# Stage one of a two-layer graph network: the weights' payload exchanged in place by VectorE, and made blocks handled one step later by ScalarE, TensorE and SyncE

## The chip, the cores and the metric

One core of one Trainium2 chip. The metric is the device time of one launch in microseconds (us); the kernel before takes 4022.61 us, the median of 3 runs (4020.82 to 4023.14). The engines are TensorE (PE, its weight loads PEld), VectorE (DVE), ScalarE (ACT), GpSimd (POOL) and SyncE (SP, which issues most DMAs). Each runs its own instructions in order, and they meet at semaphores.

## The reference

12,500 nodes of 32 features, 200,000 edges sorted by `dst`. Two layers, each `x = layernorm(x + layer(x))`:

```
layer 0:  out[src[e]] += x[dst[e]] * weight[e]
layer 1:  h = relu(edge_attr_8 @ w1) ; w = h @ w2            # per edge, 4 blocks of 8x8
          out[dst[e]] += tensor_product(x[src[e]], edge_attr_4[e], w[e])
```

Layer 0 gathers by `dst`, the sorted index, and sums by `src`, which is in no order. The change lies wholly in layer 0 ("stage one").

## The kernel before

Edges are cut into 392 blocks of 512 (128 partitions x `T` = 4). Stage one treats them in two ways.

**The 328 ordinary blocks** (`NA`). A *made* block `a` is built from the sorted side: SP loads a window of 128 rows of x (`window`), DVE writes a one-hot matrix `oh_b` in bf16 (`one_hot`, L1323, 128x512), PE transposes it (`one_hot_turn`, L991), ACT copies it out of PSUM (`one_hot_out`, L789), PE multiplies it with the window (`pick`, L1000), ACT scales by the edge weights (`send`, L796), and SP stores it to a table in HBM (`store`, L557). PE's and ACT's `make(a)` do the first half for block a and the second half for block a-1; SP's `feed(a)` loads the window of a+2 and stores a-1. There are two buffers of `oh_b`, so `one_hot(a)` waits for the transposes of block a-2. Blocks are made in six groups (`SIZES` = 32, 44, 60, 64, 64, 64). The edges of a group are also sorted by `src` on DVE (a bitonic network of min and max, L1338 and L1340, on a 128x256 tile of keys, with transposes on PE between its halves, `fold`, L1013).

**Steps.** The main loop runs over steps i = 0 to 327, on every engine in its own order. In step i, POOL gathers block i in sorted order from the table, four indirect DMAs of 128 rows (`pull`, L682), at most four blocks ahead of the sums (`SLOTS` = 4). ACT (every second or third step, `one_hots`, L816 and L822) or DVE (L1412) has written a one-hot over 256 targets, PE multiplies (`scatter`, L1031), and DVE adds the sums into `big` at a base that it loads into a register (`add_rows`, L1432). While group g is summed, group g+1 is made: step i makes blocks `made(i)` to `made(i+1)-1`, two in some steps of groups 0 and 1, one in most others, none in the last four steps of a group and none from step 260 on. The first gather of a group waits until the group is sorted and all its blocks are stored.

DVE's step is: `add_rows(i-1)`, `one_hot` of the step's made blocks, `one_hots(i+1)` if ACT doesn't make them, pieces of an unrelated split of the edge attributes (L1311, L1314, which wait for ACT's L774 and L777), then the sort operations that a planner has put into step i (`sorts`). ACT's step is `one_hots(i+1)`, `make` of the same step's blocks, pieces of the split, `payload(i)`. PE's step is `scatter(i)`, the folds, `make` of the same step's blocks.

**The 64 hybrid blocks** (`HB`), edges of the first three windows of nodes, are sorted too, in one tile of 128x256 keys, but with their weights as a payload. The planner spreads this sort over steps 41 to 194, and the blocks are summed in steps 197 to 324. One exchange (`hsort.exchange`, 113 of them) reads keys and payload of one buffer and writes the other: DVE compares (L1475), takes min and max (L1476, L1477); ACT copies the whole payload tile, 128x256, to the other buffer (`payload`, L844); DVE then overwrites each half where the comparison holds (L1480, L1481), after waiting for ACT's copy. `payload(i)` is the last thing in ACT's step i, so it stands behind `make` of step i, which needs the `oh_b` that DVE wrote in step i.

Stage two (from about 1915 us) sweeps the 392 blocks for layer 1; the change doesn't touch it.

Of the kernel before, what the change touches and what calls it, by code (L numbers as in the profile page):

```python
# [7 lines left out]
BF16 = mybir.dt.bfloat16  # L8
I32 = mybir.dt.int32
ALU = mybir.AluOpType  # L10
# [15 lines left out]
WIN = P  # L26
SLOTS = 4
RING = 8
PRIME = 6
EPS = 1e-5  # L30
PAD = 1.7014118346046923e38
# [227 lines left out]
def gnn_kernel(nc, x, src, dst, first, weight, sh, es, w1, w2, out):  # L259
# [8 lines left out]
    with ctx:  # L268
# [34 lines left out]
        w1k = sb("w1k", [KROWS, HID], BF16)  # L303
        w2s = sb("w2s", [P, 2, HID])
        keyf = sb("keyf", [P, 2, T])
        oh_b = sb("oh_b", [P, 2, T, WIN], BF16)
        oht = sb("oht", [P, 2, T, P])
        oh = sb("oh", [P, 2, T, WIN])
        same = sb("same", [P, SLOTS, T, P])
# [33 lines left out]
        def early(cols):  # L343
# [2 lines left out]
        oh0 = [early(T * WIN0), early(T * WIN0), same[:, :, :, :].rearrange("p q t n -> p (q t n)")[:, 0:T * WIN0],  # L346
               hT[:, :, :, :].rearrange("p b c n -> p (b c n)")[:, 0:T * WIN0]]
        oh0 = [v.rearrange("p (t n) -> p t n", t=T) for v in oh0]
        sq0 = same[:, :, :, :].rearrange("p q t n -> p (q t n)")[:, T * WIN0:2 * T * WIN0].rearrange("p (t n) -> p t n", t=T)
        keys2 = [early(COLS) for _ in range(2)]  # L350
        ids = early(COLS).bitcast(I32)
# [13 lines left out]
        def late(cols):  # L365
            spare[0] += cols
            return x1[:, spare[0] - cols:spare[0]]
        hkeys = [late(COLS) for _ in range(2)]
        hwgt = [late(COLS) for _ in range(2)]
        hmask = late(P)  # L370
        hdst = late(COLS)
        hrel = late(COLS)
# [28 lines left out]
        s_one, s_oneps, s_onet, s_pick, s_sent = map(sem, ("s_one", "s_oneps", "s_onet", "s_pick", "s_sent"))  # L401
        s_built, s_built2, s_rel, s_oh0a, s_sq0 = map(sem, ("s_built", "s_built2", "s_rel", "s_oh0a", "s_sq0"))
        s_sort, s_fold, s_oh0, s_acc0, s_added0 = map(sem, ("s_sort", "s_fold", "s_oh0", "s_acc0", "s_added0"))
        s_hx, s_hxs, s_hid, s_hbuilt, s_hsort, s_hfold, s_hcopy, s_hmask = map(
            sem, ("s_hx", "s_hxs", "s_hid", "s_hbuilt", "s_hsort", "s_hfold", "s_hcopy", "s_hmask"))
        s_hrow, s_hone, s_hpick, s_hturn, s_hmps, s_hmsg = map(
            sem, ("s_hrow", "s_hone", "s_hpick", "s_hturn", "s_hmps", "s_hmsg"))
        s_stored = [sem(f"s_stored{q}") for q in range(SLOTS)]
# [97 lines left out]
        def _(eng):  # L506
# [65 lines left out]
                if a == 2:  # L572
                    weights_in()
            for i in range(NA):
                for a in range(made(i), made(i + 1)):
                    feed(a)
                for n in pieces(i):
                    split_io(n % U, n // U)
            for q in range(SLOTS):
                eng.wait_ge(s_stored[q], 16 * slot_uses(NA, q))  # L580
            eng.wait_ge(s_added0, NSB)
# [187 lines left out]
        def _(eng):  # L769
# [65 lines left out]
                eng.wait_ge(s_hxs, 2)  # L835
                nc.scalar.activation(hxs[:, :, 1, :], hx, ACT.Copy).then_inc(s_hxs, 1)

            def payload(i):

                for n in HNAMES:  # L840
                    if HSTEP[n] == i and is_exchange(n):
                        b = hfrom(n)
                        eng.wait_ge(s_hsort, HPOS[n])
                        nc.scalar.activation(hwgt[1 - b], hwgt[b], ACT.Copy).then_inc(s_hcopy, 1)  # L844

            def hturn_out(h):

                eng.wait_ge(s_hpick, h + 1)
# [4 lines left out]
            def hsend(h):  # L853

                eng.wait_ge(s_hmps, h + 1)
                if h > 0:
                    eng.wait_ge(s_acc0, order_h(h - 1) + 1)
                for t in range(T):
                    at = hcolumn(h, t)
                    last = nc.scalar.activation(hmsg[:, t, :], hmsg_ps[:, t, :], ACT.Copy,  # L860
                                                scale=hwgt[hfrom("split")][:, at:at + 1])
                last.then_inc(s_hmsg, 1)

            eng.wait_ge(s_w, 16)
# [4 lines left out]
            for i in range(NA):  # L869
                if i + 1 < NA and by_scalar(i + 1):  # L870
                    one_hots(i + 1)
                if i in HTAKES:
                    hsend(HTAKES.index(i))
                if i + 1 in HTAKES:
                    hturn_out(HTAKES.index(i + 1))
                for a in range(made(i), made(i + 1)):
                    make(a)
                for n in pieces(i):
                    split(n % U, n // U)
                if i == SIZES[0] + 4:  # L880
                    pieces_of_x()
                payload(i)

            def comb_out(n, s, k):
                eng.wait_ge(L[n]["comb_ps"], after(s))
# [97 lines left out]
        def _(eng):  # L983
            eng.wait_ge(s_const, CONSTS)

            def one_hot_turn(a):
                eng.wait_ge(s_one, a + 1)
                if a >= 2:
                    eng.wait_ge(s_onet, bank_use(a))
                for t in range(T):  # L990
                    last = nc.tensor.transpose(turn_ps[bank(a)][:, t, :], oh_b[:, a % 2, t, :], identb[:, :])  # L991
                last.then_inc(s_oneps, 1)

            def pick(a):
# [53 lines left out]
            def hfold(i):  # L1048

                for k in range(9, 16):  # L1050
                    for way in ("in", "back"):
                        if HSTEP.get((way, k)) == i:
                            b = hfrom((way, k))
                            eng.wait_ge(s_hsort, HPOS[(way, k)])
                            eng.wait_ge(s_onet, lone)
                            eng.wait_ge(s_sent, lone)
                            for c in range(2):
                                nc.tensor.transpose(hkey_ps[:, c * P:(c + 1) * P], hkeys[b][:, c * P:(c + 1) * P], ident[:, :])
                                last = nc.tensor.transpose(hpay_ps[:, c * P:(c + 1) * P], hwgt[b][:, c * P:(c + 1) * P],
                                                           ident[:, :])  # L1060
                            last.then_inc(s_hfold, 1)
                if HSTEP["lowest"] == i:
                    eng.wait_ge(s_hsort, HPOS["lowest"])
                    nc.tensor.transpose(hkey_ps[0:HB, 0:P], hsrc[:, 0:P:2], ident[:, :]).then_inc(s_hfold, 1)
                if HSTEP["rel"] == i:
                    eng.wait_ge(s_hsort, HPOS["rel"])
                    nc.tensor.transpose(hpay_ps[:, 0:HB], hlow[0:HB, :].to_broadcast([HB, P]), ident[0:HB, 0:HB])\
                        .then_inc(s_hfold, 1)
# [43 lines left out]
            for i in range(NA):  # L1112
                scatter(i)
                g = group_of(i)
                if g + 1 < GROUPS:
                    fold(g + 1, i - BEGIN[g])
                hfold(i)
                if i in HTAKES:
                    hjoin(HTAKES.index(i))
                if i + 1 in HTAKES:  # L1120
                    hpick(HTAKES.index(i + 1))
                if i + 2 in HTAKES:
                    hrows(HTAKES.index(i + 2))
                for a in range(made(i), made(i + 1)):
                    make(a)
                if i in HTAKES:
                    hscatter(HTAKES.index(i))
                if i == NA - 2:
                    eng.wait_ge(s_step, 9)
                    nc.tensor.matmul(fold_ps[0][0:1, 0:1], ext[:, 4:5], onescol[:, :], start=True, stop=True)\  # L1130
                        .then_inc(s_flagps, 1)
# [114 lines left out]
        def _(eng):  # L1246
# [71 lines left out]
                V.tensor_copy(keyf[:, k % 2, :], ids[:, bass.ds(s * T, T)]).then_inc(L[n]["keyf"], 1)  # L1318

            def one_hot(a):  # L1320
                if a >= 2:
                    eng.wait_ge(s_oneps, a - 1)
                V.tensor_tensor(oh_b[:, a % 2, :, :], spread(iota_sb[:, :], 1, T),  # L1323
                                spread(rel[:, (HB + a) * T:(HB + a + 1) * T], 2, WIN), ALU.is_equal).then_inc(s_one, 1)

            def sort(g, task):
# [135 lines left out]
            def hsort(task):  # L1462
# [6 lines left out]
                def exchange(name, d):  # L1469
                    b = hfrom(name)  # L1470
                    keys_in, keys_out = hhalves(hkeys[b], d), hhalves(hkeys[1 - b], d)
                    pay_in, pay_out = hhalves(hwgt[b], d), hhalves(hwgt[1 - b], d)
                    bits = lambda v: v.rearrange("p (n x) -> p n x", x=1 << d)
                    eng.wait_ge(s_hsort, HPOS[name])
                    V.tensor_tensor(bits(hmask), keys_in[:, :, 0, :], keys_in[:, :, 1, :], ALU.is_gt).then_inc(s_hmask, 1)  # L1475
                    V.tensor_tensor(keys_out[:, :, 0, :], keys_in[:, :, 0, :], keys_in[:, :, 1, :], ALU.min)  # L1476
                    V.tensor_tensor(keys_out[:, :, 1, :], keys_in[:, :, 0, :], keys_in[:, :, 1, :], ALU.max)  # L1477
                    eng.wait_ge(s_hmask, HCOPY[name] + 1)
                    eng.wait_ge(s_hcopy, HCOPY[name] + 1)
                    V.copy_predicated(pay_out[:, :, 0, :], bits(mask), pay_in[:, :, 1, :])  # L1480
                    V.copy_predicated(pay_out[:, :, 1, :], bits(mask), pay_in[:, :, 0, :]).then_inc(s_hsort, 1)  # L1481

                if now("build"):
                    V.tensor_copy(hwgt[0], wgt[:, 0:HB * T])
                    V.tensor_scalar(hsrc_i, dst_i[:, 0:HB * T], low_mask, 1 << 30, ALU.bitwise_and, ALU.bitwise_or)\
                        .then_inc(s_hbuilt, 1)
                    eng.wait_ge(s_hbuilt, 1)
# [19 lines left out]
                for k in range(9, 16):  # L1507
                    if now(("in", k)):
                        b = hfrom(("in", k))
                        eng.wait_ge(s_hfold, HFOLD[("in", k)] + 1)  # L1510
                        V.tensor_copy(hwgt[b], hpay_ps[:, 0:COLS])
                        V.tensor_tensor(hkeys[b].rearrange("p (c n) -> p c n", c=2),
                                        hkey_ps[:, 0:COLS].rearrange("p (c n) -> p c n", c=2),
                                        spread(signs[:, k - 9, :], 1, 2), ALU.mult).then_inc(s_hsort, 1)
# [3 lines left out]
                    if now(("back", k)):  # L1518
                        b = hfrom(("back", k))
                        eng.wait_ge(s_hfold, HFOLD[("back", k)] + 1)  # L1520
                        V.tensor_copy(hwgt[b], hpay_ps[:, 0:COLS])
                        V.tensor_copy(hkeys[b], hkey_ps[:, 0:COLS]).then_inc(s_hsort, 1)
                    for d in range(7, -1, -1):
                        if now(("row", k, d)):
# [362 lines left out]
```

## Time and profile before

| what | value |
|---|---|
| median of 3 runs | 4022.61 us |
| the profiled execution, its own time | 4024.6 us |
| its span, first to last instruction | 4022.9 us |
| busy share PE, DVE, ACT, POOL | 80%, 77%, 65%, 69% |
| POOL's gathers of stage one | 1312, 1296.1 us busy, from 107.9 to 1912.3 us |
| ACT's payload copies L844 | 113, 48.2 us busy |
| DVE waiting for them at L1480 | 166.1 us, 74 times |

Busy time is summed per engine, and overlapping instructions are merged; "idle before" is the time in which an engine had nothing running before an instruction, with the event that ended it. A wait that is marked "issue" is time in which the engine waited for nothing that the profile shows (its own sequencer). The stages share the span unevenly: stage one is the first 1915 us.

### The profile page before, as it was taken

Reading aid. Unit: us, or ns where it says so; the run is one execution under the profiler, and the core shown is the slowest. Engines: PE = TensorE matmul, PEld = TensorE weight load, DVE = VectorE, ACT = ScalarE, POOL = GpSimd, SP = SyncE. Lnnn points to the kernel's source line nnn. Section 1 sums busy time; section 2 is a strip of 40 time slices with the busy share of each in tenths; the row PEclk is TensorE's granted clock in tenths of the full one; section 3 lists DMA queues with packets and bytes.
Section 4 is the critical chain, followed back from the end, with each engine's and each line's share of the span. In section 5 each row is a group of like instructions: output and inputs, shape, how many; then the busy total and the mean of one; then the engine's idle time right before and its main releaser. Section 6 shows DMA issues by size and latency. Waiting matters only on the chain. (4 is left out here: it accounts for less than half of the span.)

```text
span 4022.9 us, 76340 instructions
## 1 busy us (share of the span) xinstructions
PE 3206.4 (80%) x18827; PEld 2373.1 (59%) x18827; DVE 3095.5 (77%) x6807; ACT 2603.9 (65%) x7907; POOL 2794.6 (69%) x2915
## 2 busy tenths in 40 slices
PE   7676766765767988777698888888888888888887
PEld 6555544543445765443666666666666666666666
DVE  6677777666767877776488888888888888888885
ACT  5554445444454554443288888888888888888883
POOL 0767667667677777777377777777777777777771
PEclk9999999999998555666599999999999999999996
DMA  2111111111111221111111111111111111111110
GB/s 71 37 40 36 41 34 39 36 37 35 35 38 37 41 41 36 24 26 24 61 29 28 28 28 28 28 28 28 28 28 28 28 28 28 28 28 28 28 28 21
DMA packets 230922, 132.66 MB, mean 33 GB/s; under 512 B 106208, under 2 KB 222120, under 8 KB 230584
## 3 DMA queue, kind: packets, MB, share of 16 engines
q0 software_dynamic: 92160, 47.37, 9.1%
q1 hardware_dynamic: 138552, 82.92, 7.3%
q8 instruction: 79, 1.29, 0.1%
q14 instruction: 131, 1.07, 0.1%
HBM read 95.69 MB, written 34.34 MB: 32 GB/s over the span
## 5 line engine op out<-in xcount | busy, mean ns | idle before, releaser
L695 POOL DMA_INDIRECT gat<-nodes,gidx x1568 | 1482.1, 945 | 486.3 <-issue 419.9
L682 POOL DMA_INDIRECT gat<-msgs,sh_sb x1312 | 1296.1, 988 | 610.1 <-issue 367.5
L1170 PE MATMUL ps_w<-w2s,hT 128*128 128x256 f32 x6272 | 1424.9, 380 | 0.0
L1170 PEld LDWEIGHTS ps_w<-w2s,hT 128*128 128x128 f32 x6272 | 1195.1, 191 | 202.5 <-issue 0.8
L1687 DVE TENSOR_REDUCE red<-prod 128x192 f32<-128x1536 f32 x392 | 682.8, 1742 | 0.2
L1000 PE MATMUL ps_w<-xwin,oht 128*128 128x32 f32 x2624 | 603.6, 394 | 10.9 <-ACT comb L796 7.2
L1000 PEld LDWEIGHTS ps_w<-xwin,oht 128*128 128x128 f32 x2624 | 592.1, 330 | 14.8 <-issue 13.3
L894 ACT ACTIVATE hT<-ps_h 128x512 f32<-128x512 f32 x784 | 425.7, 594 | 252.9 <-PE ps_h L1159 228.3
L914 ACT ACTIVATE junk<-iota_sb,nrel 128x128 f32<-128x128 f32 x1568 | 496.8, 392 | 0.1
L796 ACT ACTIVATE comb<-ps_w,wgt 128x32 f32<-128x32 f32 x1312 | 269.9, 289 | 288.4 <-PE ps_w L1000 288.1
L991 PE MATMUL ps_w<-identb,oh_b 128*128 128x128 bf16 x1312 | 200.2, 308 | 309.9 <-DVE oh_b L1323 307.3
L789 ACT ACTIVATE oht<-ps_w 128x512 f32<-128x512 bf16 x328 | 196.4, 599 | 363.6 <-PE ps_w L991 360.4
L905 ACT ACTIVATE coef<-gat,sh_sb 128x32 f32<-128x32 f32 x1568 | 417.2, 344 | 0.0
L991 PEld LDWEIGHTS ps_w<-identb,oh_b 128*128 128x128 bf16 x1312 | 137.7, 145 | 452.6 <-DVE oh_b L1323 424.0
L1675 DVE TENSOR_TENSOR prod<-ps_w,coef 128x768 f32<-128x768 f32 x392 | 373.2, 952 | 0.3
L1681 DVE TENSOR_TENSOR prod<-ps_w,coef 128x768 f32<-128x768 f32 x392 | 371.7, 948 | 0.0
L1653 DVE TENSOR_TENSOR vv<-gat,sh_sb 128x192 f32<-128x192 f32 x196 | 70.8, 361 | 321.2 <-issue 291.3
L919 ACT ACTIVATE oh<-junk,onescol 128x512 f32<-128x512 f32 x392 | 282.9, 722 | 18.1 <-PE ps_a L1181 1.4
L1181 PE MATMUL ps_a<-oh,msg 128*32 128x128 f32 x1568 | 84.2, 284 | 246.6 <-DVE big L1710 242.1
L1159 PE MATMUL ps_h<-hs,w1k 72*128 72x512 bf16 x784 | 238.6, 386 | 21.6 <-DMA hs<-es_split 21.3
L1323 DVE TENSOR_TENSOR oh_b<-iota_sb,rel 128x512 bf16<-128x512 f32 x328 | 220.4, 685 | 25.1 <-PE ps_w L991 16.9
L1181 PEld LDWEIGHTS ps_a<-oh,msg 128*32 128x32 f32 x1568 | 35.2, 108 | 320.8 <-DVE msg L1700 250.3
(183 smaller groups left out, 3852.3 us busy)
## 6 DMA issues: line engine op xcount, KB each, us to landing
hs<-es_split SPq DMA_DIRECT2D x294, 96.0 KB
gat<-nodes,gidx POOLq DMA_INDIRECT x1568, 2.4
msgs<-comb SPq DMA_DIRECT2D x328, 64.0 KB
gat<-msgs,sh_sb POOLq DMA_INDIRECT x1312
es_split<-es_b SPq DMA_DIRECT2D x147, 64.0 KB
es_sb<-es SPq DMA_DIRECT2D x49, 128.0 KB
xwin<-x SPq DMA_DIRECT2D x328, 16.0 KB
sh_sb<-sh SPq DMA_DIRECT2D x8, 392.0 KB, 5.6
```

The lines of the kernel that those rows point to most:

```text
L682: nc.gpsimd.indirect_dma_start(out=gat[:, q, t, :], out_offset=None, in_=msgs[g], in_offset=bass.IndirectOffsetOnAxis(ap=pull_i[g % 2][:, ...
L695: nc.gpsimd.indirect_dma_start(out=gat[:, q, t, :], out_offset=None, in_=table, in_offset=bass.IndirectOffsetOnAxis(ap=gidx[:, q, t:t + 1] ...
L894: nc.scalar.activation(hT[:, k % 2, c, :], ps_h[:, c, :], ACT.Relu, scale=(2.0 / BASIS) ** 0.5).then_inc(L[1][f"ht{c}"], 1)
L905: last = nc.scalar.activation(coef[:, k % 2, 2:6, t * MUL:(t + 1) * MUL], gat[:, q, t, :].rearrange("p (u c) -> p c u", c=4), ACT.Identity ...
L914: last = nc.scalar.activation(sq[:, t, :], iota_sb[:, :], ACT.Square, bias=nrel[:, bass.ds(s * T + t, 1)])
L919: nc.scalar.activation(oh[:, k % 2, :, :], sq[:, :, :], ACT.Relu, scale=-1.0, bias=onescol[:, :])\
L991: last = nc.tensor.transpose(turn_ps[bank(a)][:, t, :], oh_b[:, a % 2, t, :], identb[:, :])
L1000: last = nc.tensor.matmul(pick_ps[bank(a)][:, t, :], oht[:, a % 2, t, :], xwin[:, a % SLOTS, :], start=True, stop=True)
L1170: last = nc.tensor.matmul(ps_w[:, at, t % 2 * HID:(t % 2 + 1) * HID], hT[:, k % 2, c, t * P:(t + 1) * P], w2s[:, c, :], start=(c == 0), st ...
L1675: V.tensor_tensor(prod[:, 3:6, :, :, :], spread(weights_at(k)[:, 3, :, :, :], 1, 3), coefs_at(k, 3, 6), ALU.mult)
L1681: V.tensor_tensor(prod[:, 0:3, :, :, :], weights_at(k)[:, 0:3, :, :, :], coefs_at(k, 0, 3), ALU.mult).then_inc(L[1]["pv"], 1)
L1687: V.tensor_reduce(red[:, k % 2 * T:(k % 2 + 1) * T, 0:6, :].rearrange("p t c w -> p c t w"), prod[:, :, :, :, :], AX_X, ALU.add)\
```

## The change

1. The payload `hwgt` is one buffer, exchanged in place by DVE. It saves the lower half in a new tile `hkept` with a copy of 128x128, overwrites the lower half from the upper one, and then the upper from `hkept`. ACT's `payload` is gone; two semaphores are replaced by one, `s_hkept`, on which DVE waits for itself.
2. PE, ACT and SP handle in step i the blocks that DVE made in step i-1; on ACT and SP the pieces of the split now come ahead of them.
3. `oh_b` has four buffers (`ONES`), laid into the unused second half of `hT`; `one_hot(a)` waits for the transposes of a-4.

```
+ONES = 4
-        oh_b = sb("oh_b", [P, 2, T, WIN], BF16)
+        oh_b = hT[:, :, :, :].rearrange("p b c n -> p (b c n)")[:, T * WIN0:2 * T * WIN0].bitcast(BF16)\
+            .rearrange("p (q t n) -> p q t n", q=ONES, t=T)
-        hwgt = [late(COLS) for _ in range(2)]
+        hwgt = late(COLS)
+        hkept = late(P)
 # SyncE
             for i in range(NA):
-                for a in range(made(i), made(i + 1)):
-                    feed(a)
                 for n in pieces(i):
                     split_io(n % U, n // U)
+                for a in range(made(max(i - 1, 0)), made(i)):
+                    feed(a)
 # ScalarE
-            def payload(i):
-                for n in HNAMES:
-                    if HSTEP[n] == i and is_exchange(n):
-                        b = hfrom(n)
-                        eng.wait_ge(s_hsort, HPOS[n])
-                        nc.scalar.activation(hwgt[1 - b], hwgt[b], ACT.Copy).then_inc(s_hcopy, 1)
...
-                for a in range(made(i), made(i + 1)):
-                    make(a)
                 for n in pieces(i):
                     split(n % U, n // U)
+                for a in range(made(max(i - 1, 0)), made(i)):
+                    make(a)
                 if i == SIZES[0] + 4:
                     pieces_of_x()
-                payload(i)
 # TensorE
-                for a in range(made(i), made(i + 1)):
+                for a in range(made(max(i - 1, 0)), made(i)):
                     make(a)
 # VectorE
             def one_hot(a):
-                if a >= 2:
-                    eng.wait_ge(s_oneps, a - 1)
+                if a >= ONES:
+                    eng.wait_ge(s_oneps, a - ONES + 1)
...
-                    V.tensor_tensor(bits(hmask), keys_in[:, :, 0, :], keys_in[:, :, 1, :], ALU.is_gt).then_inc(s_hmask, 1)
+                    V.tensor_tensor(bits(hmask), keys_in[:, :, 0, :], keys_in[:, :, 1, :], ALU.is_gt)
+                    V.tensor_copy(bits(hkept), pay[:, :, 0, :]).then_inc(s_hkept, 1)
                     V.tensor_tensor(keys_out[:, :, 0, :], keys_in[:, :, 0, :], keys_in[:, :, 1, :], ALU.min)
+                    eng.wait_ge(s_hkept, 2 * HCOPY[name] + 1)
+                    V.copy_predicated(pay[:, :, 0, :], bits(mask), pay[:, :, 1, :]).then_inc(s_hkept, 1)
                     V.tensor_tensor(keys_out[:, :, 1, :], keys_in[:, :, 0, :], keys_in[:, :, 1, :], ALU.max)
-                    eng.wait_ge(s_hmask, HCOPY[name] + 1)
-                    eng.wait_ge(s_hcopy, HCOPY[name] + 1)
-                    V.copy_predicated(pay_out[:, :, 0, :], bits(mask), pay_in[:, :, 1, :])
-                    V.copy_predicated(pay_out[:, :, 1, :], bits(mask), pay_in[:, :, 0, :]).then_inc(s_hsort, 1)
+                    eng.wait_ge(s_hkept, 2 * HCOPY[name] + 2)
+                    V.copy_predicated(pay[:, :, 1, :], bits(mask), bits(hkept)).then_inc(s_hsort, 1)
```

The planner's costs and its assignment of work to steps are not changed.

## Rows read from the trace of the kernel before

**Rows 1.** Busy time by stretch: us from the start, length, each engine's busy us (instructions), clock.
```profile
107.00:366.00 259.00, 177.09 (x1051) 135.34 (x1051) 191.31 (x578) 132.75 (x392) 179.14 (x180) 1.00 0.19 37
366.00:560.00 194.00, 143.02 (x839) 108.51 (x839) 139.88 (x427) 99.65 (x307) 125.03 (x124) 1.00 0.20 41
560.00:800.00 240.00, 147.53 (x880) 105.47 (x881) 171.81 (x595) 113.26 (x334) 167.18 (x165) 1.00 0.18 35
800.00:1250.00 450.00, 290.56 (x1713) 205.25 (x1716) 311.99 (x1096) 215.66 (x634) 320.56 (x321) 1.00 0.19 37
...
1600.00:1912.00 312.00, 236.19 (x1471) 122.47 (x1469) 227.57 (x584) 125.20 (x340) 236.38 (x249) 0.65 0.14 24
```

**Rows 2.** Waits of POOL, 107 to 1250 us: total us, times, longest.
```profile
POOL gat L682 <- issue: 214.8, 705, 0.3
...
POOL gat L682 <- PE ps_d L1031: 73.2, 45, 4.2
POOL gat L682 <- PE ps_a L1031: 55.9, 36, 4.5
POOL gat L682 <- DVE spans L1405: 4.6, 1, 4.6
```

**Rows 3.** Waits of POOL, 1250 to 1912 us.
```profile
POOL gat L682 <- issue: 152.7, 501, 0.3
```

**Rows 4.** Waits of DVE, 107 to 366 us.
```profile
DVE es_sb L1311 <- ACT es_b L774: 11.6, 5, 5.0
DVE big L1432 <- PE ps_a L1031: 7.2, 2, 6.2
DVE big L1432 <- PE ps_d L1031: 6.0, 6, 1.2
```

**Rows 5.** Waits of DVE, 366 to 560 us.
```profile
DVE x L1480 <- ACT x L844: 19.7, 7, 4.3
DVE big L1432 <- PE ps_a L1031: 3.8, 4, 1.0
```

**Rows 6.** Waits of DVE, 560 to 800 us.
```profile
DVE x L1480 <- ACT x L844: 44.2, 21, 4.0
...
DVE es_b L1314 <- ACT es_b L777: 5.8, 2, 4.7
```

**Rows 7.** Waits of DVE, 800 to 1250 us.
```profile
DVE x L1480 <- ACT x L844: 102.3, 46, 5.6
...
DVE es_sb L1311 <- ACT es_b L774: 10.7, 4, 3.5
```

**Rows 8.** All engines in order of time, 835 to 837 us: start, length, instruction.
```profile
836.63 0.44 ACT L844 ACTIVATE x<-x 128x256 f32<-128x256 f32 x1
...
837.17 0.30 DVE L1480 COPY_PREDICATED x<-x 128x128 f32<-128x128 int32 x1 [5.29 <-ACT x L844]
```

**Rows 9.** Waits of PE, 107 to 1250 us.
```profile
PE ps_w L991 <- DVE oh_b L1323: 285.0, 128, 6.3
```

**Rows 10.** Exchange compares L1475 alone, by stretch: DVE busy us (instructions).
```profile
366.00:560.00 194.00, 1.97 (x7) 1.00 0.20 41
560.00:800.00 240.00, 10.85 (x38) 1.00 0.18 35
800.00:1250.00 450.00, 19.20 (x68) 1.00 0.19 37
```

**Rows 11.** DVE in order of time, 843 to 844 us.
```profile
843.32 0.28 DVE L1340 TENSOR_TENSOR sh_sb<-sh_sb 128x128 f32<-128x128 f32 x1
843.64 0.29 DVE L1338 TENSOR_TENSOR sh_sb<-sh_sb 128x128 f32<-128x128 f32 x1
843.85 0.28 DVE L1340 TENSOR_TENSOR sh_sb<-sh_sb 128x128 f32<-128x128 f32 x1
```

**Rows 12.** SyncE's last store of the group of steps 136 to 199.
```profile
906.62 0.33 SPq L557 DMA_DIRECT2D msgs<-comb  x1
```

**Rows 13.** POOL at the first gather of that group.
```profile
909.39 1.05 POOL L682 DMA_INDIRECT gat<-msgs,sh_sb  x1 [1.34 <-DMA msgs<-comb]
```

More of the change, by code:

```diff
@@ L403, in gnn_kernel @@
         s_sort, s_fold, s_oh0, s_acc0, s_added0 = map(sem, ("s_sort", "s_fold", "s_oh0", "s_acc0", "s_added0"))
-        s_hx, s_hxs, s_hid, s_hbuilt, s_hsort, s_hfold, s_hcopy, s_hmask = map(
-            sem, ("s_hx", "s_hxs", "s_hid", "s_hbuilt", "s_hsort", "s_hfold", "s_hcopy", "s_hmask"))
+        s_hx, s_hxs, s_hid, s_hbuilt, s_hsort, s_hfold, s_hkept = map(
+            sem, ("s_hx", "s_hxs", "s_hid", "s_hbuilt", "s_hsort", "s_hfold", "s_hkept"))
         s_hrow, s_hone, s_hpick, s_hturn, s_hmps, s_hmsg = map(
@@ L860, in hsend @@
                     last = nc.scalar.activation(hmsg[:, t, :], hmsg_ps[:, t, :], ACT.Copy,
-                                                scale=hwgt[hfrom("split")][:, at:at + 1])
+                                                scale=hwgt[:, at:at + 1])
                 last.then_inc(s_hmsg, 1)
@@ L990, in one_hot_turn @@
                 for t in range(T):
-                    last = nc.tensor.transpose(turn_ps[bank(a)][:, t, :], oh_b[:, a % 2, t, :], identb[:, :])
+                    last = nc.tensor.transpose(turn_ps[bank(a)][:, t, :], oh_b[:, a % ONES, t, :], identb[:, :])
                 last.then_inc(s_oneps, 1)
@@ L1058, in hfold @@
                                 nc.tensor.transpose(hkey_ps[:, c * P:(c + 1) * P], hkeys[b][:, c * P:(c + 1) * P], ident[:, :])
-                                last = nc.tensor.transpose(hpay_ps[:, c * P:(c + 1) * P], hwgt[b][:, c * P:(c + 1) * P],
+                                last = nc.tensor.transpose(hpay_ps[:, c * P:(c + 1) * P], hwgt[:, c * P:(c + 1) * P],
                                                            ident[:, :])
@@ L1320, in one_hot @@
             def one_hot(a):
-                if a >= 2:
-                    eng.wait_ge(s_oneps, a - 1)
-                V.tensor_tensor(oh_b[:, a % 2, :, :], spread(iota_sb[:, :], 1, T),
+                if a >= ONES:
+                    eng.wait_ge(s_oneps, a - ONES + 1)
+                V.tensor_tensor(oh_b[:, a % ONES, :, :], spread(iota_sb[:, :], 1, T),
                                 spread(rel[:, (HB + a) * T:(HB + a + 1) * T], 2, WIN), ALU.is_equal).then_inc(s_one, 1)
@@ L1471, in exchange @@
                     keys_in, keys_out = hhalves(hkeys[b], d), hhalves(hkeys[1 - b], d)
-                    pay_in, pay_out = hhalves(hwgt[b], d), hhalves(hwgt[1 - b], d)
+                    pay = hhalves(hwgt, d)
                     bits = lambda v: v.rearrange("p (n x) -> p n x", x=1 << d)
                     eng.wait_ge(s_hsort, HPOS[name])
-                    V.tensor_tensor(bits(hmask), keys_in[:, :, 0, :], keys_in[:, :, 1, :], ALU.is_gt).then_inc(s_hmask, 1)
+                    V.tensor_tensor(bits(hmask), keys_in[:, :, 0, :], keys_in[:, :, 1, :], ALU.is_gt)
+                    V.tensor_copy(bits(hkept), pay[:, :, 0, :]).then_inc(s_hkept, 1)
                     V.tensor_tensor(keys_out[:, :, 0, :], keys_in[:, :, 0, :], keys_in[:, :, 1, :], ALU.min)
+                    eng.wait_ge(s_hkept, 2 * HCOPY[name] + 1)
+                    V.copy_predicated(pay[:, :, 0, :], bits(mask), pay[:, :, 1, :]).then_inc(s_hkept, 1)
                     V.tensor_tensor(keys_out[:, :, 1, :], keys_in[:, :, 0, :], keys_in[:, :, 1, :], ALU.max)
-                    eng.wait_ge(s_hmask, HCOPY[name] + 1)
-                    eng.wait_ge(s_hcopy, HCOPY[name] + 1)
-                    V.copy_predicated(pay_out[:, :, 0, :], bits(mask), pay_in[:, :, 1, :])
-                    V.copy_predicated(pay_out[:, :, 1, :], bits(mask), pay_in[:, :, 0, :]).then_inc(s_hsort, 1)
+                    eng.wait_ge(s_hkept, 2 * HCOPY[name] + 2)
+                    V.copy_predicated(pay[:, :, 1, :], bits(mask), bits(hkept)).then_inc(s_hsort, 1)
                 if now("build"):
-                    V.tensor_copy(hwgt[0], wgt[:, 0:HB * T])
+                    V.tensor_copy(hwgt, wgt[:, 0:HB * T])
                     V.tensor_scalar(hsrc_i, dst_i[:, 0:HB * T], low_mask, 1 << 30, ALU.bitwise_and, ALU.bitwise_or)\
@@ L1510, in hsort @@
                         eng.wait_ge(s_hfold, HFOLD[("in", k)] + 1)
-                        V.tensor_copy(hwgt[b], hpay_ps[:, 0:COLS])
+                        V.tensor_copy(hwgt, hpay_ps[:, 0:COLS])
                         V.tensor_tensor(hkeys[b].rearrange("p (c n) -> p c n", c=2),
@@ L1520, in hsort @@
                         eng.wait_ge(s_hfold, HFOLD[("back", k)] + 1)
-                        V.tensor_copy(hwgt[b], hpay_ps[:, 0:COLS])
+                        V.tensor_copy(hwgt, hpay_ps[:, 0:COLS])
                         V.tensor_copy(hkeys[b], hkey_ps[:, 0:COLS]).then_inc(s_hsort, 1)
```

## The prediction

> **What bounds the kernel now.** I read the busy slices first (they show two stages, with the change in the first), then the busy time by stretch, then the waits of each engine in the same stretches, and last the order of time where a wait was long. In stage one the reader is to see that POOL's gathers are the only work that sets the end wherever they run without a gap, and that they do so only in the later part. Four gathers make a step, and each is followed by 0.30 us of issue. From 1600 to 1912 us [rows 1] that is 236.4 + 249 x 0.30 = 311.1 of 312 us: POOL is never kept waiting, and from 1250 us on its waits are issue time of at most 0.3 us [rows 3]. So what happens before 1250 us moves the end of stage one one for one, and what happens after it moves nothing until it exceeds the slack of the gathers.
>
> Before 1250 us POOL does wait, for the sums of four blocks earlier: 73.2 + 55.9 us in 81 waits [rows 2], of which 81 x 0.30 is issue, so 104.8 us, and 4.6 us once for the end of a sort: 109 us. That is the most that any change on the other engines can give in stage one. The sums are late because DVE is late, and DVE is late because it waits for ACT: at L1480 for 19.7, 44.2 and 102.3 us in the three stretches with exchanges [rows 5 to 7], 166 us in all. In the wait of 5.29 us [rows 8] ACT's copy itself takes 0.44 us; the rest is ACT's step ahead of it, `make`, which needs PE, which needs DVE's `oh_b` of the same step. PE waits 285.0 us for exactly that one-hot [rows 9]. So each step is one closed chain, DVE to PE to ACT to DVE, while every engine has idle time.
>
> **The change part by part.**
> *The payload.* ACT's copy and the wait for it go: up to 166 us of DVE's time, and 113 x 0.43 us of ACT's, which is off the path. In its place DVE has one more instruction of 128x128 per exchange. No copy of this shape from SBUF to SBUF stands in the trace. DVE's neighbours of 128x128 start 0.21 us apart when none waits for the one before, and 0.32 us when it does (843.64 to 843.85, 843.32 to 843.64) [rows 11]. The new exchange has six instructions for five. Its waits are on instructions that lie two back, which are over by the time (start 0.20, length 0.28, over at 0.48; the waiting one is due at 0.6), so I take one pitch, 0.20 us, more. Ends: nothing, if the copy is as good as hidden; and all six 0.32 us apart, 1.92 against 1.00 us, so 0.92 us more. By count of exchanges [rows 10] my value is 7 x 0.20 = 1.4, 38 x 0.20 = 7.6 and 68 x 0.20 = 13.6 us.
>
> *One step late, four buffers.* PE, ACT and SP find `oh_b` ready. PE's 285 us go; they were idle time of an engine that is busy 291 of 450 us [rows 1], and worth something only as the second half of the chain: without this part, DVE would next wait at L1432 for sums that stand behind `make` on PE. Four buffers let DVE be two steps ahead without waiting. Every DMA is issued as often as before. On SP the pieces of the split now stand ahead of the stores; SP waits there for DMAs that were waited for in the same queue before, so I take 0. What it costs: the last block of each group is stored one step later, and the group's first gather is behind it. At step 136 the store is issued at 906.62 and POOL, waiting for it, starts at 909.39, so landing takes 2.8 us [rows 12, 13], and POOL was held 1.3 us. Where gathers are the bound, the sums lag the gather by less than two steps and there are four steps between last block and first gather, so the delay hides. Where DVE is the bound (up to step 76) the ring of four is full and it shows: I take 5 us at each of steps 32 and 76 (ends 0, and a full step of 5.7 us each).
>
> *The sum*, by stretch: the larger of what POOL needs without waits and what DVE needs without waits. POOL, busy plus 0.30 us for each gather [rows 1]: 179.1 + 54.0 = 233.1; 125.0 + 37.2 = 162.2; 167.2 + 49.5 = 216.7; 320.6 + 96.3 = 416.9. DVE, length of the stretch less its waits for others [rows 4 to 7] plus the new copies: 259 - 24.8 = 234.2; 194 - 23.5 + 1.4 = 171.9; 240 - 50.0 + 7.6 = 197.6; 450 - 113.0 + 13.6 = 350.6. The larger ones: 234.2 + 171.9 + 216.7 + 416.9 = 1039.7 of 1143 us, a gain of 103.3. From it come off: 6 us, as half of DVE's 11.6 us for the split stays in the stretch where DVE and POOL are level; 10 us for the two boundaries; and 9 us, as steps are uneven and I leave a sixth of POOL's present waits in the two last stretches (23.3 + 33.1 = 56.4 us). Gain 78 us. After that the step is bound by POOL, at about 5.2 us where it is 5.7 now. In PE's and ACT's place nothing is late next: ACT is busy 216 of 450 us. The profiled execution's own 4024.6 us becomes 3946.6; it stands 2.0 us above the median, so 3945 us for the median.
>
> With the upper end for the exchange, DVE needs 170.5 + 6.4 in the second stretch and 190.0 + 35.0 = 225.0 in the third, over POOL's 216.7: 5 + 8 us less gain. With nothing for it, 1.4 us more.
>
> **The rivals.**
> (A) *The chain closes again one link on.* DVE's wait moves from L1480 to L1432 (sums) and L1311 or L1314 (ACT's split), since PE still has scatter, fold and one or two blocks in one queue. For: DVE waits there already, 7.2 + 6.0 and 11.6 us in a stretch without exchanges [rows 4], where two blocks fall in every other step. Against: PE's idle 285 us. If half of the gain from the sum goes this way, 52 us stay: less the same boundaries 42 us, 3981 us.
> (B) *The new copy and the gathers shut each other out.* If each of the 113 copies keeps a gather from running for the copy's length, at most 0.29 us as its neighbours [rows 11], POOL's steps grow by 33 us where they are the bound: 3945 + 33 = 3978 us. For: a gather takes 320.56 / 321 = 1.00 us beside the sorts and 236.38 / 249 = 0.95 us where none runs [rows 1]. Against: that is 0.05 us per gather with all of DVE's present work beside it. The Trainium skill (SBUF — State Buffer, Who interferes with whom) has it as an exclusive lock: a VectorE copy in its two-port mode and GpSimd's descriptor generation use one port pair, and the second to come is fully blocked. By that rule (B) would be certain; the rows can neither show nor refute it, having no such copy.
> (C) *Slower: the late store.* POOL pays a whole step at each of the five group boundaries, 5 x 5.7 = 28 us. It decides if DVE's time at L1480 was slack, that is if the removed wait is found in full in front of L1432 and POOL gets less than 28 us back. For: POOL was held by the store once already [rows 13]. Against: POOL's waits end with PE's sums, 105 us, and these follow DVE. With nothing back, 4023 + 28 = 4051 us.
> (D) *No difference*: the wait moves in full, the late store hides: 4023 us. It needs PE to be the bound at 65% busy.
>
> **How the numbers follow.** Forecast 64% (3945 us), (A) 17%, (B) 9%, (C) 6%, (D) 4%. The range reaches down to the full sum with no deduction, 4022.6 - 103.3 = 3919, a little lower for POOL's ceiling of 109, 3915; and up past (A) and (B) to 3995, a gain of 28. Below lies 3%, above some 15%. What this kernel's runs can tell from no change is about 0.2%, 8 us: faster 90%, same 4%, slower 6%.
>
> **What would show it.** In the profile after, (1) L844 gone and no wait of DVE in the exchange over 0.1 us; (2) PE's wait for `oh_b` at L991 down from 285 to below 60 us; (3) POOL's waits for L1031 down from 105 to about 25 us, most of it before step 76; (4) the last gather of stage one at about 1835 us instead of 1912.3, and stage two as long as before; (5) gathers not above 1.01 us each beside the sorts: 1.05 or more would be (B). A gather group that waits for the store at steps 136, 200 or 264 would speak for (C); long waits at L1432 for (A). I am wrong if POOL waits as long as before, or if its gathers grow.

## The result and the profile after

The changed kernel takes 3950.05 us, the median of 4 runs (3947.05 to 3951.52), beside 4022.85 us for the kernel before: ratio 0.9819, 95% interval 0.9802 to 0.9836. It was measured again beside the last experiments: 3947.65 us, ratio 0.9818 (0.9801 to 0.9834). The profiled execution has a span of 3949.8 us, 73.1 us less.

POOL's gathers of stage one now run from 107.0 to 1836.1 us, where they ended at 1912.3: 76.2 us less. Stage two took 3 us more in this execution (3949.8 - 1836.1 = 2113.7 us, before 4022.9 - 1912.3 = 2110.6).

Waits of POOL in the changed kernel, 107 to 1250 us (total us, times, longest), the answer to [rows 2]; the 99.9 us lie ahead of the first gather:

```profile
POOL gat L685 <- issue: 249.1, 816, 0.5
POOL gat L685 <- DVE sh_sb L1356: 99.9, 1, 99.9
POOL gat L685 <- PE ps_a L1025: 13.5, 19, 1.8
POOL gat L685 <- DMA msgs<-comb: 8.0, 2, 7.7
POOL gat L685 <- PE ps_d L1025: 7.6, 9, 1.8
POOL gat L685 <- DVE spans L1399: 6.9, 1, 6.9
```

The reader is to see that the 129.1 us of waits for PE's sums have become 21.1 us, of which 28 x 0.30 is issue, and that what is left besides stands at two group boundaries: 6.9 us for the end of a sort (step 32) and 7.7 us for the last store (step 76).

Waits of DVE in the same stretch, in answer to [rows 4 to 7]:

```profile
DVE big L1426 <- issue: 92.6, 141, 1.3
DVE sh_sb L1364 <- PE ps_h L1007: 45.1, 14, 4.5
DVE big L1426 <- PE ps_a L1025: 32.6, 17, 6.2
DVE big L1426 <- PE ps_d L1025: 13.7, 12, 3.6
DVE sh_sb L1372 <- PE ps_h L1007: 13.6, 10, 3.4
```

The exchange has no wait. DVE now waits for PE's folds and sums, 105 us in these four rows of PE, and POOL doesn't wait for it: those are waits of an engine that has time.

Busy time by stretch, cut where the same blocks are gathered as in [rows 1] (us from the start, length, PE, PEld, DVE, ACT, POOL, clock):

```profile
107.00:351.00 244.00, 179.36 (x1072) 137.93 (x1073) 193.26 (x587) 134.22 (x401) 180.47 (x183) 1.00 0.21 41
351.00:527.00 176.00, 139.60 (x826) 109.22 (x824) 142.59 (x442) 94.38 (x293) 120.85 (x122) 1.00 0.21 42
527.00:747.00 220.00, 148.50 (x905) 109.20 (x905) 178.67 (x640) 102.30 (x301) 169.46 (x164) 0.86 0.20 40
747.00:1174.00 427.00, 286.53 (x1709) 210.27 (x1709) 321.36 (x1159) 196.26 (x569) 329.13 (x322) 0.50 0.20 38
1524.00:1836.00 312.00, 232.75 (x1438) 118.67 (x1438) 223.55 (x573) 120.23 (x328) 236.18 (x249) 0.64 0.14 24
```

Lengths 259, 194, 240 and 450 us became 244, 176, 220 and 427. The last stretch is 312 us in both. A gather takes 329.13 / 322 = 1.02 us in the fourth stretch, where it took 1.00. What stands behind that mean is read under `e5` and `e6` below.

The new exchange, DVE in order of time:

```profile
844.47 0.28 DVE L1469 TENSOR_TENSOR x<-x 128x128 f32<-128x128 f32 x1
844.67 0.22 DVE L1470 COPY x<-x 128x128 f32<-128x128 f32 x1
844.81 0.28 DVE L1471 TENSOR_TENSOR x<-x 128x128 f32<-128x128 f32 x1
845.01 0.29 DVE L1473 COPY_PREDICATED x<-x 128x128 f32<-128x128 int32 x1
845.21 0.29 DVE L1474 TENSOR_TENSOR x<-x 128x128 f32<-128x128 f32 x1
845.41 0.29 DVE L1476 COPY_PREDICATED x<-x 128x128 f32<-128x128 int32 x1
```

The instruction behind the copy starts 0.14 us after it; the others of this exchange start 0.20 us apart, also L1473 and L1476, which wait for one two back.

### The profile page after: what moved, and what is told of

It reads as the page before. It is cut to its first block and busy times, and to the rows that moved or that the text cites. A ratio compares the mean times of both kernels' runs of the same rounds, so it can differ in the third digit from the quotient of the medians.

```text
span 3949.8 us, 76227 instructions
## 1 busy us (share of the span) xinstructions
PE 3190.1 (81%) x18827; PEld 2372.5 (60%) x18827; DVE 3113.3 (79%) x6920; ACT 2565.3 (65%) x7794; POOL 2803.9 (71%) x2915
## 5 line engine op out<-in xcount | busy, mean ns | idle before, releaser
L685 POOL DMA_INDIRECT gat<-msgs,sh_sb x1312 | 1303.5, 994 | 526.5 <-issue 388.1
L994 PEld LDWEIGHTS ps_w<-xwin,oht 128*128 128x128 f32 x2624 | 584.0, 325 | 25.5 <-ACT oht L792 13.1
L1153 PE MATMUL ps_h<-hs,w1k 72*128 72x512 bf16 x784 | 239.0, 387 | 21.5 <-DMA hs<-es_split 21.3
L1317 DVE TENSOR_TENSOR hT<-iota_sb,rel 128x512 bf16<-128x512 f32 x328 | 220.6, 687 | 24.4 <-PE ps_w L985 12.1
L985 PEld LDWEIGHTS ps_w<-identb,hT 128*128 128x128 bf16 x1312 | 145.6, 147 | 134.3 <-issue 93.7
L985 PE MATMUL ps_w<-identb,hT 128*128 128x128 bf16 x1312 | 199.7, 306 | 19.2 <-DVE hT L1317 17.8
```

The lines of the kernel that those rows point to most:

```text
L685: nc.gpsimd.indirect_dma_start(out=gat[:, q, t, :], out_offset=None, in_=msgs[g], in_offset=bass.IndirectOffsetOnAxis(ap=pull_i[g % 2][:, ...
L994: last = nc.tensor.matmul(pick_ps[bank(a)][:, t, :], oht[:, a % 2, t, :], xwin[:, a % SLOTS, :], start=True, stop=True)
```

## The experiments

Each ratio is to the kernel before, measured beside that run; kernels measured apart are compared by it.

**The two halves apart.** `e1` has only the in-place payload, `e2` only the late handling with four buffers.

```
# e1: the change, but on PE, ACT and SP (besides: ONES = 2; on ACT and SP the split pieces behind the blocks)
                for a in range(made(i), made(i + 1)):
# e2: the change, but (besides: hwgt double buffered, the exchange as before)
+                payload(i)
```

> Only the payload exchanged in place by VectorE; blocks handled in the same step as before, two one-hot buffers. Theory (closed chain VectorE to TensorE to ScalarE to VectorE in each step): the wait in the exchange (166 us before) goes, but TensorE still waits for the one-hot of the same step, over 150 us at the transposes, and part of the wait returns in front of VectorE's add of the sums; 40 to 60 us faster than before, 3963 to 3983 us. Rival (ScalarE's copy is the whole cost, the late handling only decoration): all of the 73 us, 3945 to 3955 us.

Measured: 3974.5 us (3969.75 to 3978.61), ratio 0.987 (0.9854 to 0.9887), 50 us faster than before beside it. The theory holds in its size, not in its details: PE's wait for the one-hot was to be over 150 us and is 133.3, and DVE's wait came back in front of the split, not of the sums.

> Only the late handling and the four one-hot buffers; the payload still copied by ScalarE, at the end of its step, double buffered. Theory (closed chain): ScalarE's make finds its blocks ready, so the copy comes earlier in VectorE's step; the wait in the exchange falls from 166 us to 60 to 100 us, TensorE's wait for the one-hot below 40 us; 25 to 50 us faster than before, 3973 to 3998 us. Rival (ScalarE's copy is the whole cost): within 8 us of before, 4015 to 4031 us.

Measured: 3947.26 us (3943.52 to 3953.65), ratio 0.9802 (0.9786 to 0.9818). The theory misses by 26 us and the rival by more: the late handling alone gives all that the change gives. DVE's waits in `e1`, 107 to 1250 us:

```profile
DVE es_sb L1305 <- ACT es_b L777: 44.0, 16, 5.3
DVE big L1426 <- PE ps_a L1025: 29.1, 18, 6.1
DVE es_b L1308 <- ACT es_b L780: 26.3, 10, 7.1
```

PE's in `e1`:

```profile
PE ps_w L985 <- DVE hT L1317: 133.3, 77, 6.3
```

DVE's and POOL's in `e2`, same stretch:

```profile
DVE x L1482 <- ACT x L846: 117.8, 55, 8.0
```
```profile
POOL gat L684 <- PE ps_d L1033: 14.8, 10, 7.7
POOL gat L684 <- PE ps_a L1033: 13.1, 17, 1.9
```

With the payload on DVE but blocks handled at once, DVE waits for ACT at the split instead, 70.3 us at L1305 and L1308, which stand behind `make` of the step on ACT, and PE still waits 133.3 us for the fresh one-hot. With blocks handled late, DVE waits 117.8 us for ACT in the exchange, and POOL hardly waits. Where each half earns its time is seen from when the first gather of a step starts (us, from POOL's rows in order of time; the last column is the last gather):

| kernel | step 32 | step 76 | step 200 | last |
|---|---|---|---|---|
| before | 295.8 | 563.5 | 1263.5 | 1912.3 |
| `e1`, payload only | 294.7 | 545.0 | 1207.6 | 1857.2 |
| `e2`, late only | 280.0 | 526.6 | 1185.3 | 1833.8 |
| the change | 279.8 | 527.8 | 1189.0 | 1836.1 |
| the change again (`e11`) | 280.4 | 528.0 | 1190.3 | 1839.2 |

Up to step 32 no exchange runs (the first is at 362.6 us in the change, at 381.5 in `e1`), so the payload can earn nothing there. POOL's waits for the sums in `e1`, 107 to 294 us, are those of the kernel before to a tenth (there 13.5 and 7.7 us from 107 to 295):

```profile
POOL gat L685 <- PE ps_a L1025: 13.5, 7, 3.6
POOL gat L685 <- PE ps_d L1025: 7.7, 6, 2.8
```

Late handling alone takes 15 to 16 us out of these steps, and that is most of the 21 us by which `e1`'s last gather is behind the change's. From step 32 to step 200 each half brings nearly the whole: 967.7 us before, 912.9 in `e1`, 905.3 in `e2`, 909.2 in the change.

Why the wait of 117.8 us costs `e2` nothing is seen from DVE's row from 350 to 527 us, the part of the exchanges in which DVE is the bound:

```profile
DVE x L1482 <- ACT x L846: 3.5, 2, 2.1
```

Only 3.5 of the 117.8 us fall there. The rest falls where a step takes 5.2 to 5.3 us of POOL and DVE, without the new copy, needs 4.6 and 4.2 (190.0 us for 165 gathers and 337.0 for 321, lengths less waits [rows 6, 7], four gathers a step): it fills time that DVE has.

**The buffers.** `e3` is the change with `ONES = 2`; `e4` is `e1` with four.

> The whole change with two one-hot buffers where it has four. Theory: late handling needs the buffers, since VectorE writes the one-hots of step i while TensorE has not begun those of step i-1; VectorE waits before most one-hots, the chain is half closed again: 10 to 40 us slower than the change, 3960 to 3990 us. Rival (the buffers are slack): within 5 us of the change, 3945 to 3955 us.

Measured: 3960.74 us (3958.41 to 3964.99), ratio 0.9842 (0.9825 to 0.9858), some 10 us slower than the change by the ratios, the low end of what was expected. DVE's waits in `e3`, 107 to 1250 us:

```profile
DVE hT L1317 <- PE ps_w L985: 48.5, 26, 4.6
```

DVE waits so before 26 one-hots, not before most; the change has no such wait in that stretch (12.1 us in the whole kernel, all ahead of step 0). The ratios' intervals of `e3` and the change overlap a little; the profile places the loss, as the gathers reach step 32 at 289.4 us instead of 279.8 and step 76 at 540.1 instead of 527.8.

> The payload exchanged in place and four one-hot buffers, but blocks handled in the same step. Theory: TensorE still meets a one-hot that VectorE has just written, and buffers don't help an engine that waits for data; equal to the payload alone within 4 us. Rival (the buffers let VectorE run ahead and are the useful half of the second part): within 5 us of the change, 3945 to 3955 us.

Measured: 3969.1 us (3968.66 to 3972.66), ratio 0.9862 (0.9845 to 0.9878). The median is 5 us below `e1`'s, and the intervals overlap: not to be told from it. Buffers help only the late handling, as the theory has it.

**The order of the split.** `e10` puts it behind `make` again on ACT and SP, blocks still late.

```
                for a in range(made(max(i - 1, 0)), made(i)):
                    make(a)
+                for n in pieces(i):
+                    split(n % U, n // U)
```

> The change with the pieces of the edge attributes' split behind the made blocks on ScalarE and SyncE, as before the change. Theory (VectorE's waits for the split, 11.6 us before step 41 and 27 us up to 1250 us before the change, cost only where VectorE is the bound): 0 to 8 us slower than the change, 3948 to 3958 us. Rival (the split ahead is a large part of what late handling brought): 12 us and more, over 3960 us.

Measured: 3952.06 us (3949.68 to 3954.92), ratio 0.9833 (0.9816 to 0.9849), beside 3947.65 for the change. That is 4 us, with intervals that overlap, so no difference is shown. DVE waits 42.8 and 18.5 us for the split instead of 4.8 and 1.4, and little of it is seen, again because most lies behind the gathers. In the two rows:

```profile
DVE es_sb L1305 <- ACT es_b L777: 42.8, 12, 7.0
DVE es_b L1308 <- ACT es_b L780: 18.5, 7, 4.0
```

The gathers reach step 76 at 534.3 us, 6.5 us later than in the change, and the last one is at 1838.7, between the change's 1836.1 and `e11`'s 1839.2.

> The change itself, once more on the chip of these runs, as the measure for them. 3944 to 3954 us by both theories.

Measured: 3947.65 us (3945.93 to 3949.28), as told above.

**What an instruction on DVE costs the gathers.** `e5` adds two copies to each exchange, `e6` two instructions with two inputs.

```
+                    V.tensor_copy(bits(hrel[:, 0:P]), pay[:, :, 0, :])          # e5
+                    V.tensor_copy(bits(hrel[:, P:COLS]), pay[:, :, 0, :])
+                    V.tensor_tensor(bits(hrel[:, 0:P]), pay[:, :, 0, :], pay[:, :, 0, :], ALU.max)   # e6, and the same for P:COLS
```

> The change with two more VectorE copies of 128x128 in each of the 113 exchanges, into an idle tile. It prices the new copy, on VectorE and on the gathers beside it. Theory (VectorE has slack behind the gathers after step 76, and the copy doesn't hold them): 0.2 us each on VectorE, felt only in the exchanges before step 76, about 17 of them; gathers stay at 1.02 us in the stretch of steps 110 to 195; 3 to 10 us slower than the change, 3953 to 3960 us. Rival (copies and gathers shut each other out): gathers grow by up to 0.2 us beside each added copy, 20 to 45 us slower, 3970 to 3995 us, and more than with the same number of two-input instructions.

> The same as the run with two more copies, but the two added instructions are max of the payload with itself, two inputs from the same memory and the same size. Theory (neither form holds the gathers, only time on VectorE counts; these take 0.28 us where a copy takes 0.22 us): within 5 us of the run with copies, 3953 to 3962 us. Rival (copies hold the gathers and two-input instructions don't): close to the change, 3950 to 3958 us, while the copies cost 20 us and more.

Measured: `e5` 3965.38 us (3963.58 to 3966.14), ratio 0.9861 (0.9845 to 0.9878); `e6` 3981.28 us (3976.87 to 3987.17), ratio 0.9899 (0.9882 to 0.9915). My theory is wrong in both, and so is the rival's order: the two-input instructions cost more than the copies. The stretch from the first gather of step 76 to that of step 200 (124 steps, 496 gathers), one row each of the change, `e5` and `e6`:

```profile
528.00:1189.00 661.00, 446.13 (x2684) 326.45 (x2684) 509.78 (x1823) 305.46 (x895) 509.78 (x497) 0.62 0.20 39
```
```profile
529.00:1206.00 677.00, 446.78 (x2684) 326.76 (x2684) 540.04 (x2035) 305.55 (x895) 521.94 (x496) 0.72 0.18 38
```
```profile
530.00:1225.00 695.00, 447.97 (x2684) 327.91 (x2684) 551.47 (x2038) 305.82 (x890) 538.79 (x496) 0.74 0.18 37
```

POOL's busy time for the same gathers grows by 12.2 and 29.0 us, and that is most of the 16 and 34 us by which the stretch is longer. The trace has 104 of the 113 exchanges in it, so an added copy costs 12.2 / 208 = 0.06 us of gather and a two-input instruction 29.0 / 208 = 0.14 us. The same gathers take 509.8 us in the change, 511.1 in `e11` and 505.8 in `e10`, whose DVE work is the same, so each of the two prices may be off by some 0.02 us. So DVE's work is not free behind the gathers: it lengthens them. The Trainium skill (SBUF — State Buffer, Who interferes with whom) says that a VectorE instruction with two SBUF inputs contends with a GpSimd instruction that reads SBUF, and that a copy in the two-port mode blocks it fully. The first agrees with `e6`. For the second, the copy's 0.06 us is under a third of its 0.22 us, less than the two-input form costs; no run here shows a full block of its length on average.

The means hide that few gathers pay for nearly all of it. Shortest, median and longest gather (ns) before, in `e6` and in `e9` (a later run, in which ACT copies the payload again):

```profile
L682 POOL DMA_INDIRECT gat<-msgs,sh_sb x1312: 939/945/1725, 107.9 to 1912.3; - x188
L685 POOL DMA_INDIRECT gat<-msgs,sh_sb x1312: 938/944/4905, 107.3 to 1874.0; - x188
L693 POOL DMA_INDIRECT gat<-msgs,sh_sb x1312: 940/944/2352, 109.7 to 1798.7; - x188
```

In steps 76 to 199, gathers of over 1.5 us number 6 before, 13 in the change, 24 in `e5` and 32 in `e6`. What they take above 0.945 us each comes to 4, 18, 34 and 46 us, while the other gathers of the stretch take 19 to 26 us above it in all four. One of the change, on POOL, and the last instruction of a run on DVE in which each one overlaps the next, from 586.99 us on, with the one behind it:

```profile
587.33 3.65 POOL L685 DMA_INDIRECT gat<-msgs,sh_sb  x1 [0.30 <-issue]
```
```profile
589.89 0.29 DVE L1476 COPY_PREDICATED x<-x 128x128 f32<-128x128 int32 x1
590.61 0.42 DVE L1426 TENSOR_TENSOR big<-ps_a,big 128x256 f32 x1 [0.44 <-issue]
```

DVE pauses at 590.18, and the gather is over 0.8 us later, at 590.98. Of the 32 gathers over 1.5 us in the two profiles of the change, 26 end 0.81 or 0.82 us after the end of a DVE instruction that the next one doesn't overlap, even where the pause is only 0.03 us. So the rows read as if such a gather were held until DVE's run of overlapping instructions breaks; a copy or a two-input instruction more makes the run longer. Most gathers beside such runs aren't caught, and no run here puts pauses in on purpose, so this is a reading and not a test.

**Removing what is left.** The change leaves 27 us of waits up to step 76, where DVE is the bound. `e7` takes load off DVE there; `e8` also begins the 64 blocks' sort at step 76.

```
# e7 (besides: EARLY, 44 sort operations, is done in the last 12 blocks before step 0)
+EARLY = list(itertools.takewhile(lambda n: not is_fold(n), sort_names(1)))
-                if i == SIZES[0] + 4:
+                if i == BEGIN[2] + 8:
                     checks()
-                if i == SIZES[0] + 6:
+                if i == BEGIN[2] + 10:
                     weights()
+def handled(i):
+    return made(i + 1) if made(i + 1) in [BEGIN[g] + 1 for g in range(2, GROUPS + 1)] else made(i)
# e8, besides
-HSTART = SIZES[0] + 8
+HSTART = BEGIN[2]
```

> The change with VectorE's load before step 76 lightened: 44 sort operations of the second group done in the last 12 blocks before step 0, where VectorE waits for TensorE; the checks and the weights of stage two prepared at steps 84 to 86 instead of 36 to 38; and the last block of each group handled in its own step, not one late. Theory (VectorE is the bound only until step 76, and POOL's remaining 26 us of waits are there: 7 at step 32 for the sort, 7 at step 76 for the late store, 12 in between): 12 to 24 us faster than the change, 3926 to 3938 us. Rival (what is left is latency of the sort through TensorE, not VectorE's load): within 6 us of the change, 3944 to 3952 us.

> The last kernel with the sort of the 64 blocks begun at step 76 instead of 40, so that no exchange falls where VectorE is the bound; the planner then packs each later step denser (its level 5.0 for 4.85 us). Theory: 2 to 6 us faster than the last one where its stretch 32 to 76 still shows POOL waiting, otherwise equal to it within 3 us, 3922 to 3938 us. Rival (the denser steps come over POOL's 5.2 us a step): 5 to 20 us slower than the last one.

Measured: `e7` 3940.35 us (3938.25 to 3941.28), ratio 0.9797 (0.9781 to 0.9814), some 8 us better than the change and short of the 12 to 24 expected. The gathers reach step 76 16 us earlier than in the change (511.4 against 527.8 us), but half is given back after it, where they are longer beside the moved work (516.5 against 509.9 us for steps 76 to 199). The wait at step 32 is gone; at step 76 POOL still waits 6.3 us for the last store, where it was 7.7, so storing the block in its own step takes little of that wait. `e8` 3922.24 us (3917.03 to 3922.84), ratio 0.975 (0.9734 to 0.9766), 18 us better than `e7`: more than I expected, and the rival, that the denser steps would exceed POOL's, falls. Its gathers reach step 76 at 501.6 us, without a wait there, and the steps to 199 take 662 us where `e7`'s take 670. In `e8` no wait of POOL's gathers is over 0.3 us in all of stage one; up to 1250 us (102.2 us lie ahead of the first gather):

```profile
POOL gat L694 <- issue: 261.6, 858, 0.3
POOL gat L694 <- DMA msgs<-comb: 102.5, 2, 102.2
POOL gat L694 <- PE ps_d L1034: 1.2, 4, 0.3
POOL gat L694 <- PE ps_a L1034: 1.2, 4, 0.3
```

`e9` is `e8` with the payload copied by ACT again, as in `e2`.

> The fastest kernel so far (3922 us) with the payload copied by ScalarE again, double buffered, all else the same: late handling, four buffers, sort from step 76. Theory (the late handling is the whole cure and the in-place payload adds only instructions on VectorE, of which each added copy lengthened the gathers by 0.07 us in all): VectorE waits for ScalarE some 100 us, but POOL has no waits over 0.3 us, and the time is 0 to 10 us shorter, 3912 to 3923 us. Rival (the denser exchanges from step 76 on need VectorE's own copy): POOL waits for the sums again, 5 to 25 us slower, 3927 to 3947 us.

Measured: 3907.28 us (3903.29 to 3910.59), ratio 0.9715 (0.9699 to 0.9732), faster than both kernels of the case and than `e8`, by 14 us by the ratios, more than the theory gave it. DVE waits for ACT in it as follows:

```profile
DVE x L1491 <- ACT x L855: 100.4, 51, 6.0
```

and steps 76 to 199 of `e8` and of `e9` compare so:

```profile
502.00:1164.00 662.00, 442.14 (x2653) 323.33 (x2653) 526.92 (x1895) 302.80 (x884) 510.81 (x497) 0.72 0.19 39
```
```profile
502.00:1150.00 648.00, 444.06 (x2653) 323.03 (x2653) 512.09 (x1783) 338.45 (x997) 496.82 (x497) 0.90 0.19 40
```

The 14 us between the stretches are POOL's busy time: 510.81 against 496.82 us for 497 gathers, with 112 instructions fewer on DVE. POOL waits in neither. So once POOL never waits, the in-place payload costs 14 us, through the length of the gathers. Here too it is the long ones: 19 over 1.5 us in `e8`, 5 in `e9`, with 21.5 and 4.4 us in all above 0.945 each. `e9`'s DVE has one instruction less in an exchange and pauses in it 51 times for ACT; the two are not told apart.

## Why the prediction was right, and where it was not

The time was forecast as 3945 us, with a gain of 78; it came to 3950 and 73. Point by point:

- *POOL is the bound wherever it doesn't wait, and the gain is the waits that go*: shown. The last stretch is 312 us in both, and the 76.2 us at the last gather are, to 1 us, the difference of POOL's waits (105 + 4.6 us before; 12.7 + 7.4 + 6.9 us after, issue deducted), less the 7 us by which its gathers became longer (1296.1 to 1303.5 us busy), plus the 0.9 us by which the first gather starts earlier.
- *The sum by stretch*: 234.2 + 6 + 5 = 245 us for the first, measured 244; 171.9 + 5 = 177, measured 176; 216.7 + 416.9 + 9 = 643 for the last two, measured 220 + 427 = 647. The larger of POOL's need and DVE's need, stretch by stretch, was a good rule, but part of the closeness is luck. The waits taken off DVE's length leave out rows of 5.4 us in the first stretch (3.9 of them at L1314) and 3.3 in the second; with them the sum is 4 us lower. And the 9 us kept for waits in the last two stretches came by another way: only 0.9 us of waits for sums stand there, while the same 486 gathers take 10.9 us longer (487.7 to 498.6), which the sum had at nothing.
- *The new copy at 0.20 us of DVE*: 0.14 us more in the exchange shown.
- *Boundaries*: 5 us each at steps 32 and 76; measured 6.9 and 7.7 us. The size fits at both, the cause only at step 76 (the store, issued at 525.45, gather at 527.85); at step 32 POOL waits for the sort's end, as before the change, when it waited 4.6 us. None at 136, 200 or 264, as foreseen.
- *Signs*: no wait in the exchange; PE's matmuls have no wait at the transposes left in that stretch; last gather foretold for 1835 us, came at 1836.1; waits for sums 12.7 us, foretold 25.
- *Rival (B), gathers held by the copy*: foreseen as all or nothing at 33 us, with gathers above 1.01 us as the warning and 1.05 as the proof. Gathers came to 1.02 us beside the sorts, 7 us in all. The effect is there, smaller, and it isn't the copy's alone: `e2`, which has no such copy, has 5 of the 7 us (1301.4 us busy), and in `e6` the two-input instruction costs more than the copy does in `e5`.

What the prediction had wrong is the division of credit: "worth something only as the second half of the chain" for the late handling, and "up to 166 us of DVE's time" for the payload. I took the exchange's wait as what DVE lacks. Shown by `e1` and `e2`: late handling alone brings 78 us (0.9802), the payload alone 50 us (0.987), both together no more than the late handling alone (0.9819 and 0.9818). Before step 32, where no exchange runs, only the late handling earns, 15 to 16 us; the premise that DVE is late because it waits at L1480 doesn't hold there. From step 32 on they are two cuts through one ring, not two savings. And the wait of 166 us was no measure of the gain, since after step 76 DVE may wait 100 us and more without holding POOL (`e2`, `e9`). The sum came out right as it takes the larger of two needs, which doesn't ask who removed the wait.

What stays open: the change and `e2` differ by only 3 us in steps 76 to 199 (509.78 and 507.12 us of gathers; 13 and 14 gathers over 1.5 us), while `e8` and `e9`, which differ by the same edit, are 14 us apart (19 and 5 such gathers). That the exchanges are packed denser in the latter pair is a guess; no run separates it, nor does one show which gathers get caught.

## What to carry to other kernels

When engines wait for each other in a ring within one step, letting the consumers work one step behind their producer opens it, if there are buffers for it (two instead of four cost some 10 us here); count the gain as the waits of the engine that sets the end, not of the one that waits longest. After one cut, ask whether a second cut of the same ring still buys anything: here it bought nothing, and later cost 14 us. Where POOL's gathers are the bound, price each VectorE instruction beside them by the gathers' length too, and look at the longest gathers as well as at the mean.

## What the runs showed of the hardware

A two-input VectorE instruction of 128x128 added beside the gathers lengthens them by 0.14 us on average, a copy of the same size by 0.06 us (`e5`, `e6`). Nearly all of it lies in a few gathers of 1.5 to 4.9 us where the median is 0.944, and 26 of the 32 such gathers in the two profiles of the change end 0.81 or 0.82 us after VectorE's run of overlapping instructions breaks.

The second concerns TensorE's clock. In the profiled execution of the change the granted clock was 0.50, its lower level of 1.2 GHz, over steps from 747 to 1174 us, with PE busy 286.5 of 427 us; in `e2`'s it was the full 2.4 GHz over the same steps:

```profile
527.00:1185.00 658.00, 448.96 (x2692) 327.72 (x2692) 496.85 (x1724) 341.66 (x1006) 507.12 (x496) 1.00 0.18 39
```

That is 658 us against 661 for the change, and PE's busy time is nearly the same, 449.0 and 446.1 us. DVE waited 36.5 us for PE's folds at L1364 between 725 and 1180 us in the change and for no single fold line of `e2` more than 2.2 us; POOL waited for neither. The difference is not one of the two kernels. The change's own second profile (`e11`) has 0.82 from 749 to 1175 us, `e3`, which has the in-place payload, has 1.00 over these steps, and the four executions of the change have a mean clock from 0.851 to 0.916 at times within 5 us. What moved the clock isn't settled by these runs.
